# Making the bfloat16 parts of sorted messages in the gather's PSUM bank, with ScalarE rounding the first two parts

## What was changed

Sorted messages: `relu_s` becomes two ScalarE instructions, one that writes the float32 relu back to PSUM bank q and one that writes the relu rounded to bfloat16 into the upper halves of `terms`. VectorE's first subtraction (`first_rest`) works in the bank; a new ScalarE copy (`middle_s`) rounds the rest to bfloat16, and VectorE's second subtraction (`second_rest`) reads the bank. `middle_s` stands in ScalarE's `widen`, between the copies to `hot_s` and `hot_p`, so inside `relus`, ahead of `relu_p`. `second_rest(q)` now stands behind `add_s` of the next quad. The gather's next use of a bank waits for `s_parts` in place of `s_added`.

```diff
--- before.py
+++ after.py
@@ -342,6 +342,7 @@
         s_added = sem("s_added")
         p_added = sem("p_added")
         s_relu = sem("s_relu")
+        s_mid = sem("s_mid")
         p_relu = sem("p_relu")
         s_rest = sem("s_rest")
         s_parts = sem("s_parts")
@@ -741,7 +742,14 @@
             def relu_s(l, j, q):
 
                 act.wait_ge(s_added, l * LAYER_QUADS + j * BLOCK_QUADS + (q + BLOCK_QUADS + 1))
-                nc.scalar.activation(terms[:, q, :], terms[:, q, :], ACT.Relu).then_inc(s_relu, 1)
+                nc.scalar.activation(bank(q), terms[:, q, :], ACT.Relu).then_inc(s_relu, 1)
+                nc.scalar.activation(high(terms[:, q, :], QUAD * FEAT), terms[:, q, :], ACT.Relu).then_inc(s_relu, 1)
+
+            def middle_s(l, j, q):
+
+                wait_alone(act, "act", s_rest, l * LAYER_QUADS + j * BLOCK_QUADS + (q + 1))
+                wait_alone(act, "act", s_done, l * LAYER_QUADS + j * BLOCK_QUADS + (q + BLOCK_QUADS - 1))
+                nc.scalar.activation(high(rest_s[:, q % 2, :], QUAD * FEAT), bank(q), ACT.Copy).then_inc(s_mid, 1)
 
             def relu_p(l, j, q):
 
@@ -755,6 +763,7 @@
                 wait_alone(act, "act", hots_loaded[q], (l * BODIES + (j + 1)) * 16)
                 wait_alone(act, "act", s_done, l * LAYER_QUADS + j * BLOCK_QUADS + (q + BLOCK_QUADS - 1))
                 nc.scalar.activation(hot_s[:, q % 2, :], packed[:, 0:QUAD * SORT_WINDOW], ACT.Copy).then_inc(hs_ready, 1)
+                middle_s(l, j, q)
                 wait_alone(act, "act", p_done, l * LAYER_QUADS + j * BLOCK_QUADS + (q + BLOCK_QUADS - 1))
                 nc.scalar.activation(hot_p[:, q % 2, :], packed[:, QUAD * SORT_WINDOW:], ACT.Copy).then_inc(hp_ready, 1)
 
@@ -923,7 +932,7 @@
             nc.vector.memset(b2_split[:, :, :], 0.0)
             step(nc.vector.memset(ones_b[:, :], 1.0))
             for semaphore, value in ((flushed, 2), (es_taken, 1), (ep_taken, 1), (ep_stored[0], 16), (ep_stored[1], 16),
-                                     (g_filled, BLOCK_QUADS), (s_added, BLOCK_QUADS), (s_done, BLOCK_QUADS),
+                                     (g_filled, BLOCK_QUADS), (s_added, BLOCK_QUADS), (s_parts, BLOCK_QUADS), (s_done, BLOCK_QUADS),
                                      (p_done, BLOCK_QUADS), (gg_taken, BLOCK_QUADS), (g_used, 1)):
                 dve.sem_inc(semaphore, value)
 
@@ -1196,16 +1205,19 @@
                 dve.wait_ge(gathered[q], (l * BODIES + (j + 1)) * (16 * QUAD))
                 nc.vector.tensor_tensor(mine, rows[:, q, :], mine, ALU.add).then_inc(p_added, 1)
 
-            def parts(l, j, q):
+            def first_rest(l, j, q):
+
+                dve.wait_ge(s_relu, quad(l, j, q) * 2 + 2)
+                nc.vector.tensor_tensor(bank(q), bank(q), high(terms[:, q, :], QUAD * FEAT), ALU.subtract).then_inc(s_rest, 1)
+
+            def second_rest(l, j, q):
 
                 at = quad(l, j, q)
-                whole, left, last = terms[:, q, :], rest_s[:, q % 2, :], last_s[:, q % 2, :]
-                n = QUAD * FEAT
-                dve.wait_ge(s_relu, at + 1)
+                dve.wait_ge(s_mid, at + 1)
+                dve.wait_ge(s_rest, at + 1)
                 dve.wait_ge(s_done, at + (BLOCK_QUADS - 1))
-                nc.vector.tensor_tensor(left, whole, high(whole, n), ALU.subtract).then_inc(s_rest, 1)
-                dve.wait_ge(s_rest, at + 1)
-                nc.vector.tensor_tensor(last, left, high(left, n), ALU.subtract).then_inc(s_parts, 1)
+                nc.vector.tensor_tensor(last_s[:, q % 2, :], bank(q), high(rest_s[:, q % 2, :], QUAD * FEAT),
+                                        ALU.subtract).then_inc(s_parts, 1)
 
             def flush(l, j, h, first=False):
 
@@ -1267,13 +1279,17 @@
                 a, b = (j * 2 - 4, 0), (j * 2 - 3, 1)
 
                 def turn(q):
-                    parts(l, j, q)
+                    first_rest(l, j, q)
                     if q < BLOCK_QUADS - 1:
                         add_s(l, j, q + 1)
+                        second_rest(l, j, q)
                         add_p(l, j, q + 1)
                     elif not last:
                         add_s(l, j + 1, 0)
+                        second_rest(l, j, q)
                         add_p(l, j + 1, 0)
+                    else:
+                        second_rest(l, j, q)
 
                 if builds and j == 2:
                     dve.wait_ge(relT_filled, 2)
@@ -1536,7 +1552,7 @@
                 pe.wait_ge(hot_here[v % 2][h], (v // 2 + 1) * 16)
                 if j == 0:
                     pe.wait_ge(x_split, l * len(CHUNKS) + CHUNK_OF_QUAD[q] + 1)
-                pe.wait_ge(s_added, v * BLOCK_QUADS + q + 1)
+                pe.wait_ge(s_parts, v * BLOCK_QUADS + q + 1)
                 for t in range(q * QUAD, (q + 1) * QUAD):
                     c = (t % QUAD) * FEAT
                     for k in range(SPAN[t]):
@@ -1558,7 +1574,7 @@
                 v = l * BODIES + j
                 whole, left, last = terms[:, q, :], rest_s[:, q % 2, :], last_s[:, q % 2, :]
                 pe.wait_ge(hs_ready, v * BLOCK_QUADS + q + 1)
-                pe.wait_ge(s_parts, v * BLOCK_QUADS + q + 1)
+                pe.wait_ge(s_parts, (v + 1) * BLOCK_QUADS + q + 1)
                 for t in range(QUAD):
                     for part in (high(whole, QUAD * FEAT), high(left, QUAD * FEAT), high(last, QUAD * FEAT)):
                         ins = nc.tensor.matmul(ps[:, bass.ds(col, SORT_WINDOW)], part[:, t * FEAT:(t + 1) * FEAT],
@@ -1643,7 +1659,7 @@
                 if not last:
                     gather(l, j + 1, 1)
                 else:
-                    pe.wait_ge(s_added, (l + 1) * LAYER_QUADS + BLOCK_QUADS)
+                    pe.wait_ge(s_parts, (l + 1) * LAYER_QUADS + BLOCK_QUADS)
                     for h in range(TAIL):
                         transposed(l, first + h, h, tail_zh)
                 scatter_s(l, j, 3, col)
```

## The computation

```python
x = feature_vector
for k in range(3):
    e = edge_vector @ edge_W[k] + edge_b[k]
    msg = relu(x[src] + e)
    agg = segment_sum(msg, dst, num_segments=n)
    z = (1.0 + eps[k]) * x + agg
    h = relu(batch_norm(z @ W1[k] + b1[k]))
    x = relu(layer_norm(h @ W2[k] + b2[k]))
out = layernorm(x0 + x)
```

## Baseline

| what | value |
|---|---|
| median of three runs | 1324.95 us (1324.38 to 1328.82) |
| profiled execution, its time and span | 1323.49 us, 1321.6 us |
| TensorE matmuls busy | 1225.2 us (93%), mean granted clock 0.965 |
| VectorE busy | 1030.6 us (78%) |
| ScalarE busy | 652.4 us (49%) |
| GpSimd busy | 887.3 us (67%) |
| ScalarE relu of a sorted quad, L744, x156 | 624 ns each, 97.3 us |
| VectorE first subtraction, L1206, x156 | 684 ns each, 106.7 us |
| VectorE second subtraction, L1208, x156 | 697 ns each, 108.7 us |
| VectorE `add_s`, L1190, x156 | 688 ns each, 107.3 us, idle before 132.8 us, of it 126.3 on TensorE's gather |

### Its profile

One profiled execution on the slowest core, in us unless ns is written; L12 is line 12 of the kernel. 1 busy time (PEld: TensorE's weight loads), 2 busy tenths in 40 slices (PEclk: granted clock), 3 DMA queues, 4 the chain that ended last, 5 costly groups with the idle time before them and its releaser, 6 DMA issues.

```text
span 1321.6 us, 36958 instructions
## 1 busy us (share of the span) xinstructions
PE 1225.2 (93%) x13818; PEld 1020.1 (77%) x13818; DVE 1030.6 (78%) x1964; ACT 652.4 (49%) x1255; POOL 887.3 (67%) x842
## 2 busy tenths in 40 slices
PE   3999999999997999999995899999996899999995
PEld 1555555555566988989895899999995899999995
DVE  8889988899867989898976566666666658777776
ACT  2666666666633444444452344444453435445543
POOL 0565666678777777777725777777762777777770
PEclk8999999999997999999997899999997999999997
DMA  8687888888987888788784677777776577777771
GB/s 180 235 277 257 279 295 286 298 291 267 319 265 245 273 239 245 240 243 238 239 249 145 212 222 221 224 225 224 221 223 184 170 225 224 240 233 237 239 212 42
DMA packets 253572, 310.05 MB, mean 235 GB/s; under 512 B 53837, under 2 KB 170623, under 8 KB 253415
## 3 DMA queue, kind: packets, MB, share of 16 engines
q1 hardware_dynamic: 205646, 212.37, 52.1%
q0 software_dynamic: 33280, 82.06, 19.5%
q10 hardware_dynamic: 14489, 13.40, 4.1%
HBM read 200.17 MB, written 107.55 MB: 233 GB/s over the span
## 4 chain that ended last, share of the span: by engine, by line
PE 50%; POOL 16%; DVE 14%; issue 12%; ACT 2%; DMA 2%; ACTq 2%; SPq 0%; DVEq 0%; POOLq 0%
PE ps L1545 20%; POOL rows L648 13%; PE ps L1574 5%; PE ps L1564 5%; PE ps L1516 3%; PE ps L1518 3%; PE ps L1517 3%; PE ps L1519 3%; POOL srt_dram L664 3%; PE ps L1520 3%; PE ps L1553 1%; PE ps L1583 1%; DVE region L1177 1%; DVE terms L938 1%; DVE terms L1096 1%
## 5 line engine op out<-in xcount | busy, mean ns | idle before, releaser
L648 POOL DMA_INDIRECT rows<-table_dram,src_i x416 | 433.1, 1041 | 187.4 <-issue 150.0
L664 POOL DMA_INDIRECT srt_dram<-region,pos_i x208 | 230.3, 1107 | 149.1 <-ACT region L734 62.9
L648 POOL DMA_INDIRECT rows<-x_dram,src_i x208 | 221.8, 1066 | 67.0 <-issue 59.8
L1545 PE MATMUL ps<-xs,early_words 125*128 125x128 bf16 x2720 | 251.3, 221 | 10.9 <-issue 10.9
L1545 PE MATMUL ps<-xs,region 125*128 125x128 bf16 x2584 | 241.6, 222 | 13.5 <-issue 13.5
L1545 PE MATMUL ps<-xr,early_words 125*128 125x128 bf16 x1360 | 241.7, 221 | 0.0
L1545 PE MATMUL ps<-xr,region 125*128 125x128 bf16 x1292 | 232.1, 222 | 0.0
L1545 PEld LDWEIGHTS ps<-xs,early_words 125*128 125x128 fp8e4 x2720 | 218.1, 98 | 11.3 <-issue 11.2
L1545 PEld LDWEIGHTS ps<-xs,region 125*128 125x128 fp8e4 x2584 | 208.9, 99 | 13.8 <-issue 13.6
L1190 DVE TENSOR_TENSOR terms<-ps,terms 128x512 f32<-128x512 f32 x156 | 107.3, 688 | 132.8 <-PE ps L1545 126.3
L744 ACT ACTIVATE terms<-terms 128x512 f32<-128x512 f32 x156 | 97.3, 624 | 209.9 <-DVE terms L1190 209.9
(11 more groups left out here) (191 smaller groups left out, 2538.1 us busy)
## 6 DMA issues: line engine op xcount, KB each, us to landing
ep_dram<-terms SPq DMA_DIRECT2D x52, 768.0 KB, 4.5
terms<-srt_dram SPq DMA_DIRECT2D x156, 256.0 KB
terms<-ep_dram SPq DMA_DIRECT2D x156, 256.0 KB
early_words<-hotrow_dram SPq DMA_DIRECT2D x156, 104.0 KB
region<-kept_dram SPq DMA_DIRECT2D x13, 576.0 KB
early_words<-kept_dram SPq DMA_DIRECT2D x13, 576.0 KB
region<-kept_dram SPq DMA_DIRECT2D x13, 560.0 KB
early_words<-kept_dram SPq DMA_DIRECT2D x13, 560.0 KB
```

Source lines behind the costliest of these rows:

```text
L648: pool.indirect_dma_start(rows[:, q, t * FEAT:(t + 1) * FEAT], None, source, bass.IndirectOffsetOnAxis(ap=src_i[:, c:c + 1], axis=0),).the ...
L664: pool.indirect_dma_start(srt, bass.IndirectOffsetOnAxis(ap=pos_i[:, c:c + 1], axis=0), stage_s[:, q, t, :], None).then_inc(scattered[q], 16)
L1545: ins = nc.tensor.matmul(bank(q)[:, c:c + FEAT], hot_g[v % 2][0:SLICE, h, at:at + P], x_part(part, FIRST[t] + k), start=k == 0 and part == ...
```

## A guess before measuring

TensorE, 93% busy, was taken to bound the layers. Stalls of 33, 20 and 15 us plus about 1 us at each layer end summed to 71 us, less a few, giving 1390 us, range 1358 to 1418.

## On the chip

Change in run time: +7.2%.

The changed kernel takes 1420.95 us (median of 9 runs, 1414.07 to 1431.74) against 1325.04 us of the kernel before (10 runs beside it): 1.0724 times as long, 95% interval 1.0693 to 1.0754. It is 96 us slower. The forecast was 1390 us, with a range of 1358 to 1418.

The account below looks back on a forecast made before the run.

Parts of the forecast that it names:

- The main cause: ScalarE's queue before the features: middle part waits for VectorE's subtraction behind the norms; features 2.7 us later in layer 0.
- The sizes of the stall: Later scaled tiles on TensorE: 3.3 us a body in layer 0, 2 in layer 1, 1.6 in layer 2.
- the prediction's three terms: Stall totals over about ten bodies a layer: 33 us in layer 0, 20 in layer 1, 15 in layer 2.
- The step that failed: TensorE's stalls in the three layers, counted as 33, 20 and 15 us, with no term for a lower clock.
- The load of ScalarE: 312 more ScalarE instructions of about 0.62 us, 194 us on an engine 49% busy; that load alone would fit.
- the longer way to the sorted scatter: Extra latency before the sorted scatter mostly hides behind the gathers; no size given.
- The ends of the layers: Layer ends lose the overlap of the tail transposes with the parts, about 1 us each.
- A few microseconds off for DMA gathers: VectorE's present waits for DMA gather rows: rows arrive during the new stall, so a few us come off the sum.
- The way to the other side: ScalarE's rounding and PSUM work shorten VectorE's subtractions, absorbing the stall: 1318 us; faster by over 0.3% had chance 0.03.

## Afterwards

### Why the prediction was right in direction and too small

**The main cause, as forecast.** The kernel is 96 us slower (1325.04 to 1420.95) because ScalarE works in order and its new middle part of the next body's quad 0 stands ahead of the node features, while it waits for a VectorE subtraction that stands behind the norms. TensorE opens each body with the node transposes and waits for the tiles at the end of that chain. With only that one instruction put behind the features, and all of the change's work left in, the kernel took 1361.3 us: 60 of the 96 us come from its place. The kernel before, with nothing added but a wait of ScalarE for that subtraction, took 1381.6 us, 55 us more.

**The sizes of the stall were right.** The prediction had 3.3 us more a body in layer 0, 2 us in layer 1 and 1.6 us in layer 2, on ten bodies of each layer (there are eleven): 33, 20 and 15 us. TensorE's wait for the scaled tiles went from 5.7 to 40.2 us in layer 0, from 4.7 to 24.6 us in layer 1 and from 0.3 to 13.4 us in layer 2: 34.5, 19.9 and 13.1 us more. Such a wait was 3.0 to 4.0 us long in layer 0, mostly 2.4 us in layer 1 and mostly 1.2 us in layer 2. In total it went from 10.8 us to 78.2 us, 67.4 us more, where the prediction's three terms make 68.

**The step that failed: it priced the stalls at their own length.** The prediction put TensorE's clock behind the stalls at nothing. In most bodies with a stall the granted clock was down to 0.50 (1.2 GHz) when TensorE started again, or fell to it within 1.7 us, and it was back at 1.00 only in the course of the gather that follows the node transposes. Such a slow gather took mostly 4.8 us (4.2 to 5.7) in place of 3.26. This is some 1.6 us on top of every body of layer 0 (27.2 us a body against mostly 22.3 to 23.1), and it came in seven of eleven bodies of layer 1. The same 13818 matmuls were busy for 27.7 us longer, and these 27.7 us with the 67.4 us of waiting make 95 of the 98 us between the two profiled runs. With useless matmuls in the stalls of layers 0 and 1 those gathers all took 3.26 us and the kernel took 1396.0 us, 25 us less. That is close to the whole error of the forecast, 31 us.

The trace of the kernel before held this price: one gather of its 33 behind the node transposes took 4.84 us, at a mean granted clock of 0.65, behind a wait of 2.07 us for the scaled tiles. Its page shows it too: in its 40 slices the granted clock dips to 0.7 only in the slices that hold the end of the first stage, the two layer boundaries and the end of the kernel (from 396, 694, 991 and 1289 us on), and there TensorE's own digit is only 5 to 7 tenths.

The Trainium skill's "TensorE: Matmul & The Clock Gate", section "HAM oscillation — how this bites in real kernels", tells of a loop in which each round's idle gap puts the array back to its half rate, so that the price is paid every round. This trace bears that out in layer 0, where all eleven gathers, behind stalls of 3.0 to 4.0 us, were slow. Behind the eight stalls of some 2.4 us in layer 1 six were slow and two were not, so the price was not paid in every round there; behind the nine stalls of 1.2 us in layer 2 none was slow.

**The load of ScalarE was not free.** The prediction said that 194 us more on an engine 49% busy would fit. It was 190 us, but the instructions lie on the same chain: with the two added alone, waiting for nothing, the kernel took 1349.1 us, 23 us more. Its sum had only one of the two inside the stall, the middle part. It took both at 0.62 us; those with bfloat16 output take 0.745 to 0.766 us, the float32 relu 0.59 us.

**Two smaller steps.** The prediction said that the longer way to the sorted scatter mostly hides behind the gathers. That held: TensorE waited 13.8 us there for VectorE's second subtraction, against 9.2 us before. The gathers, which now wait for that subtraction before they use a bank again, stood idle for VectorE nowhere in the profile.

**The ends of the layers.** The prediction gave about 1 us each for the tail transposes, which now wait for the second subtraction. TensorE waits 1.2 to 1.3 us there. It took a few microseconds off for DMA gathers whose rows arrive during the stalls: VectorE's wait for these rows fell from 35.1 to 27.3 us, so the sign was right. The two stretches between the layers are 3.7 and 4.0 us shorter; the cause of that is not shown.

**The way to the other side did not come.** The strongest rival had VectorE's subtractions shorter in PSUM and the stall absorbed. They did not get shorter (692 ns against 684 for the first) and there are as many of them. The Trainium skill, in "VectorE: DVE Perf Modes", section "The TRN2 errata — SBUF-src ops pay a fixed extra latency per instruction", has the float32 tensor_tensor at (N+151)/0.96 ns, which is 691 ns for 512 columns. The trace agrees, with 683 to 697 ns in either memory.

The parts do not add up: 55 us for the wait alone and 23 us for the two instructions alone make 78, 18 us short. TensorE's wait for the scaled tiles rose by 34.6 us in the one and by 14.0 us in the other, against 67.4 us in the whole change, while its busy time rose by 26.9 and 12.1 us, against 27.7. So what is missing lies in the stall and not in the clock. Only the whole change has the middle part behind the wait and the second subtraction behind the next add; no run took these apart.

### What to carry to other kernels

When a new instruction goes into an in-order queue, ask not only whether the engine has time for it but what it waits for, and who stands behind it: here a wait on a late engine, put ahead of work that was ready, cost more than the instructions themselves. When the stall lands on TensorE, price it twice, once as idle time and once as the gather after it at half clock, times the number of rounds in which the clock falls; here that was all of them behind stalls of 3 us and more, and a part of them below. To check such a price, fill the gap with useless matmuls and see whether the kernel gets faster.

### What the runs showed that was not expected

- The kernel did more work in less time: 814 added matmuls made the changed kernel 25 us faster (1420.95 to 1395.98 us).
- A short stall can cost the clock too, but not each time: in the kernel with only the two ScalarE instructions added, behind waits of 1.35 us, one body of layer 1 took 24.57 us at a mean clock of 0.93 and the next 23.00 us at 1.00, with the same 301 matmuls.
- ScalarE's 128x512 instruction with bfloat16 output into every second half-word took 0.745 to 0.776 us, with float32 output 0.59 to 0.62 us; whether it read PSUM (0.745) or SBUF (0.766 and 0.776) mattered little. The copy to `hot_s`, with its bfloat16 output side by side but an fp8 source, took only 0.66 us for 576 columns; that points to the stride, but no run changed the stride alone. The Trainium skill, in "ScalarE: Activation LUTs", section "What ACT_TABLE_LOAD costs", has 186 ns + 0.833 ns an element for float32 and bfloat16 alike, by which 512 elements would be an estimated 612 ns. The float32 rows agree; the rows with strided bfloat16 output are 0.13 to 0.16 us longer, and there the measurement decides.
